# First self attention: values of a head's end together, pieces in three banks, one maximum step behind each pair of score products

### What does this kernel compute?

```python
xq, xk, xv = (jnp.einsum('bsh,oh->bso', x, w) for w in (wq, wk, wv))
xq, xk, xv = (t.reshape(bsz, 16, seqlen, 64) for t in (xq, xk, xv))
scores = jax.nn.softmax(jnp.einsum('bhid,bhjd->bhij', xq, xk) * SCALE, axis=-1)
out = jnp.einsum('bhij,bhjd->bhid', scores, xv)
out = jnp.einsum('bso,ho->bsh', out.reshape(bsz, seqlen, 1024), wo)
x = _layernorm(x + out)
```

### What was edited?

Each score block is split in two halves (`scores(..., 0)` and `scores(..., 1)`), and a maximum step stands behind each half, where two stood behind the whole block. The last four value steps of a head stand in one row, followed by `take_out` and `max_rows`; the pieces of the head's end come behind them, in psM, psX[1], psX[0] and psM. Place "1" stays behind the second pair and ahead of two value steps; "2" moves behind the two value steps of the third pair, with "2b", now in psX[1], right behind it. A piece in a psX bank waits for all reductions (mxr) and for the rows of maxima (mb). The V pieces go from (2, 3b), (2, 3c), (2, 3d), (3, 1) to (2, 3b), (2, 3c), (3, 3), (3, 3b), T from (3, 2) to (3, 3d). A second counter, ma, counts what ScalarE alone takes out (T, V).

```diff
@@ -369,9 +369,9 @@
                       (2, "1"), (2, "2"), (2, "2b")]
             slots = dict(zip(places, qk, strict=True))
             slots[0, "3"] = slots[2, "3"] = ("O",)
-            for n, place in enumerate(((2, "3b"), (2, "3c"), (2, "3d"), (3, "1"))):
+            for n, place in enumerate(((2, "3b"), (2, "3c"), (3, "3"), (3, "3b"))):
                 slots[place] = ("V", n // 2, n % 2)
-            slots[3, "2"] = ("T",)
+            slots[3, "3d"] = ("T",)
             return slots
 
         SLOTS = task_list()
@@ -393,12 +393,14 @@
                 w.wait(f"a{b}", w.at(f"a{b}", 8 * 16))
                 w.wait(f"b{b}", w.at(f"b{b}", 4 * 16))
 
-        def misc(w, what, G, buf, more=True, bank=None, back=0):
+        def misc(w, what, G, buf, more=True, bank=None, back=(0, 0)):
 
             kind = what[0]
             ps = psM if bank is None else bank
             if w.on("tensor"):
-                w.wait("md", w.at("md", back))
+                w.wait("md", w.at("md", back[0]))
+                w.wait("ma", w.at("ma", back[1]))
                 if kind == "T":
                     w.wait("x", w.at("x"))
                     for cc in range(2):
@@ -435,7 +437,7 @@
             if kind == "T":
                 if w.on("scalar"):
                     w.wait("mi", w.at("mi"))
-                    w.eng.activation(xT[:, :, :].rearrange("p a b -> p (a b)"), ps[:, :], ACT.Copy).then_inc(sems["md"], 1)
+                    w.eng.activation(xT[:, :, :].rearrange("p a b -> p (a b)"), ps[:, :], ACT.Copy).then_inc(sems["ma"], 1)
             elif kind in "QK":
                 hi, lo = (qhi, qlo) if kind == "Q" else (khi, klo)
                 c = what[1]
@@ -461,7 +463,7 @@
                 if w.on("scalar"):
                     w.wait("bv", w.at("bv"))
                     w.wait("mi", w.at("mi"))
-                    w.eng.activation(vg[:, tt, c2 * 512:(c2 + 1) * 512], ps[:, :], ACT.Copy).then_inc(sems["md"], 1)
+                    w.eng.activation(vg[:, tt, c2 * 512:(c2 + 1) * 512], ps[:, :], ACT.Copy).then_inc(sems["ma"], 1)
             elif kind == "S":
                 if w.on("vector"):
                     w.wait("mi", w.at("mi"))
@@ -481,7 +483,7 @@
                 else:
                     w.inc("dv")
                 w.inc("var")
-            w.inc("md")
+            w.inc("ma" if kind in "TV" else "md")
 
         def root(w, buf):
 
@@ -526,7 +528,7 @@
         def build_v(w, j, b):
             if w.on("sync"):
 
-                w.waits(("md", w.at("md")), ("pv", w.at("pv", 1)))
+                w.waits(("ma", w.at("ma")), ("pv", w.at("pv", 1)))
                 tt, half = j // 2, j % 2
                 for c2 in range(2):
                     w.eng.dma_start(vd[c2 * HD:(c2 + 1) * HD, b, :, :],
@@ -534,15 +536,17 @@
                                     .rearrange("p (k d) -> p k d", d=HD)).then_inc(sems["bv"], 16)
             w.inc("bv", 2 * 16)
 
-        def largest(w, i, b):
+        def largest(w, i, b, back=(0, 0)):
 
             u, half = i // 2, i % 2
             if w.on("tensor"):
                 if i == 0:
                     w.wait(f"a{b}", w.at(f"a{b}"))
                     w.wait("mb", w.at("mb"))
-                if i == 1:
-                    w.wait("md", w.at("md", 1))
+                if i in (0, 13):
+                    w.wait("md", w.at("md", back[0]))
+                    w.wait("ma", w.at("ma", back[1]))
                 w.wait("mxr", w.at("mxr", 1))
                 w.eng.matmul(psX[:, half, :], qA[:, b, u * P:(u + 1) * P], kA[:, b, half * 512:(half + 1) * 512],
                              start=True, stop=True).then_inc(sems["mx"], 1)
@@ -573,20 +577,24 @@
                 w.inc("dv", 2)
             w.inc("mb")
 
-        def scores(w, kc, b):
+        def scores(w, kc, b, a):
 
             half = kc % 2
             if w.on("tensor"):
-                if kc == 0:
-                    w.wait(f"b{b}", w.at(f"b{b}"))
-                w.wait("e", w.at("e", 1))
-                for a, q in ((0, 0), (0, 1), (1, 0), (1, 1)):
-                    if kc == 0 and a == 1 and q == 0:
-                        w.wait("mb", w.at("mb"))
-                    kt, qt = (kB, qB) if a else (kA, qA)
+                if a == 0:
+                    if kc == 0:
+                        w.wait(f"b{b}", w.at(f"b{b}"))
+                    w.wait("e", w.at("e", 1))
+                elif kc == 0:
+                    w.wait("mb", w.at("mb"))
+                kt, qt = (kB, qB) if a else (kA, qA)
+                for q in range(2):
                     last = w.eng.matmul(psS[:, half, q, :], kt[:, b, kc * P:(kc + 1) * P], qt[:, b, q * 512:(q + 1) * 512],
                                         start=a == 0, stop=a == 1)
-                last.then_inc(sems["s"], 1)
+                if a:
+                    last.then_inc(sems["s"], 1)
+            if a == 0:
+                return
             w.inc("s")
             n = w.count.get("e", 0) % RING
             if w.on("scalar"):
@@ -661,56 +669,61 @@
                 more = not (last and j == GH - 1)
                 b, nb = j % 2, (j + 1) % 2
                 old = not (first and j == 0)
-                def steps(kc):
-
+                def step(i):
                     if more:
-                        largest(w, 2 * kc, nb)
-                        largest(w, 2 * kc + 1, nb)
-
-                def piece(where, bank=None, back=0):
+                        before = SLOTS.get(((j - 1) % GH, "3d")) if i == 0 else None
+                        largest(w, i, nb, back=(int(before is not None and before[0] in "QK"), int(before == ("T",))))
+                def piece(where, bank=None, under=(0, 0)):
                     task = SLOTS.get((j, where))
-                    if task is None:
-                        return
+                    if task is None or (last and task[0] != "O") or (not old and task[0] == "O"):
+                        return under
                     if task[0] == "O":
-                        if old:
-                            misc(w, task, G - (j == 0), 1 if j == 0 else 0)
-                    elif not last:
+                        misc(w, task, G - (j == 0), 1 if j == 0 else 0)
+                    else:
+                        if bank is not None and w.on("tensor"):
+                            w.wait("mxr", w.at("mxr"))
+                            w.wait("mb", w.at("mb"))
                         ahead = 2 if task[0] == "T" else 1
-                        misc(w, task, G + ahead, (G + ahead) % 2, bank=bank, back=back)
+                        misc(w, task, G + ahead, (G + ahead) % 2, bank=bank, back=under)
+                    return (under[0], under[1] + 1) if task[0] in "TV" else (under[0] + 1, under[1])
 
                 for p in range(KC // 2):
                     for kc in (2 * p, 2 * p + 1):
-                        scores(w, kc, b)
+                        scores(w, kc, b, 0)
+                        step(2 * kc)
+                        scores(w, kc, b, 1)
                         add_up(w, kc, j % 2)
                         if kc == 2 and j % 2 == 1 and not (first and j == 1):
                             norm_out(w, G - (j == 1), 1 if j == 1 else 0)
                         if kc == KC - 1 and not (last and j >= 2):
                             build(w, (G + (j + 2) // GH) % 2, (j + 2) % GH, b)
-                        steps(kc)
+                        step(2 * kc + 1)
                         if old and kc == 4:
                             turn_back(w)
                         if old and kc == 5:
                             divide(w, (j - 1) % GH)
+                    if p == 1:
+                        piece("1")
                     if p in (1, 2):
-                        piece(f"{p}")
                         values(w, 2 * p - 2, b)
                         values(w, 2 * p - 1, b)
                         if p == 1 and old:
                             misc(w, ("S",), G, (j + 1) % 2)
                         if p == 1 and more:
                             build_v(w, (j + 1) % GH, nb)
-                        piece(f"{p}b")
-                piece("3")
-                values(w, KC - 4, b)
+                    if p == 2:
+                        piece("2b", bank=psX[:, 1, :], under=piece("2"))
+                for kc in range(KC - 4, KC):
+                    values(w, kc, b)
+                take_out(w)
                 if more:
                     max_rows(w, nb)
-                values(w, KC - 3, b)
-                piece("3b")
-                values(w, KC - 2, b)
-                piece("3c", bank=psX[:, 1, :], back=1)
-                values(w, KC - 1, b)
-                take_out(w)
-                piece("3d", back=1)
+                first_d, first_a = under = piece("3")
+                under = piece("3b", bank=psX[:, 1, :], under=under)
+                under = piece("3c", bank=psX[:, 0, :], under=under)
+                piece("3d", under=(under[0] - first_d, under[1] - first_a))
```

(7 more changed lines are left out.)

### Where does the old version spend its time?

How to read it: one execution, slowest core, us unless ns; L and a number is a source line. 1 busy time by engine, 2 the same in 40 slices (tenths; PEclk the granted TensorE clock), 3 DMA queues, 4 the chain that set the end, 5 groups by cost and what they waited for, 6 DMA issues and landing times. The chain is left out here.

```text
span 3232.0 us, 41332 instructions
## 1 busy us (share of the span) xinstructions
PE 2859.8 (88%) x11637; PEld 1640.6 (51%) x11637; DVE 1613.0 (50%) x3266; ACT 1164.3 (36%) x1622; POOL 1673.9 (52%) x1418
## 2 busy tenths in 40 slices
PE   8999999999999999999999968882899288689786
PEld 4555555555555555555555533431899144334354
DVE  4555555555555555555555534662111555357853
ACT  2333334333434343333333423441111233245334
POOL 2666666656656666666566652224776502312343
PEclk9999999999999999999999989996899589799898
DMA  4222332332233323232233310003777200000143
GB/s 130 64 71 69 76 73 55 76 73 68 62 73 76 70 58 76 67 73 67 66 73 76 72 60 28 2 2 117 238 248 226 75 1 0 27 2 9 24 125 96
DMA packets 151406, 237.95 MB, mean 74 GB/s; under 512 B 30198, under 2 KB 75550, under 8 KB 151326
## 3 DMA queue, kind: packets, MB, share of 16 engines
q1 hardware_dynamic: 126510, 166.81, 20.8%
q0 software_dynamic: 20864, 64.06, 6.5%
q10 hardware_dynamic: 3952, 6.08, 0.5%
HBM read 89.52 MB, written 29.38 MB: 37 GB/s over the span
## 5 line engine op out<-in xcount | busy, mean ns | idle before, releaser
L612 POOL TENSOR_TENSOR a_total<-a_total,a_pr 128x1024 f32<-128x1024 f32 x384 | 906.5, 2361 | 144.9 <-ACT a_pr L596 122.5
L552 DVE TENSOR_REDUCE a_nmax<-a_psX 128x1 f32<-128x512 f32 x1024 | 656.9, 683 | 324.6 <-PE a_psX L547 299.3
L596 ACT ACTIVATE a_pr<-a_psS 128x1024 f32<-128x1024 f32 x512 | 524.6, 1025 | 461.7 <-PE a_psS L587 395.8
L624 PE MATMUL a_psO<-a_pr,a_vd 128*64 128x512 f32 x2048 | 515.6, 609 | 0.0
L612 POOL TENSOR_TENSOR a_total<-a_pr 128x1024 f32<-128x1024 f32 x64 | 153.4, 2396 | 542.5 <-ACT a_pr L596 542.5
L547 PE MATMUL a_psX<-a_kA,a_qA 128*128 128x512 f32 x1024 | 392.8, 426 | 22.9 <-DMA a_kA<-a_klo 19.6
L587 PE MATMUL a_psS<-a_qA,a_kA 128*128 128x512 f32 x1024 | 351.0, 424 | 0.2 <-ACT a_pr L596 0.2
L587 PE MATMUL a_psS<-a_qB,a_kB 128*128 128x512 f32 x1024 | 320.2, 394 | 0.2 <-DVE a_qB L569 0.2
L547 PEld LDWEIGHTS a_psX<-a_kA,a_qA 128*128 128x128 f32 x1024 | 192.7, 188 | 183.0 <-DVE a_nmax L552 117.6
L587 PEld LDWEIGHTS a_psS<-a_qA,a_kA 128*128 128x128 f32 x1024 | 185.1, 189 | 114.9 <-issue 88.3
L624 PEld LDWEIGHTS a_psO<-a_pr,a_vd 128*64 128x64 f32 x2048 | 116.3, 135 | 217.5 <-issue 207.5
(11 more groups left out here) (353 smaller groups left out, 4078.7 us busy)
## 6 DMA issues: line engine op xcount, KB each, us to landing
a_qA<-a_qhi SPq DMA_DIRECT2D x256, 128.0 KB, 2.3
a_kA<-a_khi SPq DMA_DIRECT2D x128, 128.0 KB, 2.3
a_kA<-a_klo SPq DMA_DIRECT2D x128, 128.0 KB, 2.3
a_kB<-a_khi SPq DMA_DIRECT2D x128, 128.0 KB, 2.3
a_qB<-a_qlo SPq DMA_DIRECT2D x128, 128.0 KB, 2.3
a_vd<-a_vg SPq DMA_DIRECT2D x128, 128.0 KB, 2.3
sorted_in<-g_zero SPq DMA_DIRECT2D x4, 1280.0 KB
e_xg<-sorted_in SPq DMA_DIRECT2D x40, 128.0 KB, 4.1
```

What stands on the lines that cost most here:

```text
L552: w.eng.tensor_reduce(nmax[:, half, u:u + 1], psX[:, half, :], AX.X, ALU.max, negate=True)\
L596: w.eng.activation(pr[:, n, :], psS[:, half, :, :].rearrange("p a b -> p (a b)"), ACT.Exp, scale=SCALE)\
L612: w.eng.tensor_tensor(total[:, buf, :], first, pr[:, n, :], ALU.add).then_inc(sems["ad"], 1)
L624: last = w.eng.matmul(psO[q * HD:(q + 1) * HD, :], vd[:, b, kc, :], pr[:, n, q * 512:(q + 1) * 512], start=kc == 0, stop=kc == KC - 1)
```

### How fast was the old version?

| What | Value |
|---|---|
| time, median of 3 runs | 3234.26 us (3228.73 to 3235.66) |
| the profiled execution | 3234.05 us |
| its span | 3232.0 us |
| TensorE matmul busy over the span | 2859.8 us, 88% |
| TensorE, 1000 to 1500 us (in this stage) | busy 494.75 of 500 us, granted clock 1.00 |
| VectorE, the same stretch | 268.41 us |
| ScalarE, the same stretch | 191.85 us |
| GpSimd, the same stretch | 313.03 us |

### Did it help?

New time over old: 0.9737, so faster.

The kernel takes 3148.94 us after the change (median of 8 runs, 3145.09 to 3154.53) against 3234.71 us before, measured beside it: a ratio of 0.9737, 95% interval 0.9727 to 0.9748, or 86 us less. That lies within the range and within 2 us of the forecast.

What follows compares the result with a forecast made beforehand. TensorE's own schedule in the first self attention was taken to set the end. Terms of 70 + 20 + 20 - 23 us, a gain of some 87 us, led to 3150 us, range 3125 to 3190.

Steps and rivals of the forecast that it cites:

- The wait for VectorE's reductions: At two maximum products after a pair's second score block: 0.29 us should go, four times a head, 64 heads, about 70 us.
- the wait of the piece for psX: Head's end: first psX piece waits for the row of maxima, 23 us in all; behind the third pair: nothing.
- Four value steps in one row: At a head's end: 2 x 1.94 us instead of 4 x 1.08 us, 0.4 us in three heads of four, about 20 us.
- The waits for the rows of maxima: New wait at a head's end: 1.1 us behind a Q or K piece, 0.3 us behind a V piece, 23 us.
- The DMA wait at the first maximum product: 19.6 us in all, should go because the last head of a group ends with three pieces covering the loads.
- The forecast rival: Reductions still pace the maximum steps, the 70 us don't appear; 58 us against 40 us, about 3252 us; slower given 0.06.

### Why was the prediction right?

The total was right, 3150 forecast and 3148.94 us measured, because one term too large and one too small cancelled. The main cause of the gain is what was named: TensorE, which sets the end in this stage, spends less time in waits and in restarts that its busy rows hide. Three parts of the change carry it, and each was taken back alone: without the interleaved maximum steps the changed kernel took 3189.92 us (41 us more), with the head's end in its old order 3168.01 us (19 us more), with V and T at their old places 3194.86 us (46 us more).

- The wait for VectorE's reductions at the second maximum product of every other block, forecast to bring 70 us by its removal: the wait is gone (0.23 us per product instead of 0.74 us for two), but the net is 41 us. The step that failed is the term itself: 0.29 us was multiplied with all four pairs of a head, and two of the products now wait for something else. In three heads of four the fourteenth of a head's 16 maximum products waits for the Q or K piece that VectorE is still taking out of the same bank (until 1017.90 us, the product starts at 1017.96), and the fourth pair gains nothing (3.28 us with, 3.32 us without interleaving); in the last head of a group, without such a piece, it gains 0.27 us. The first product of a head waits in the same way for the pieces of the head's end: 0.17 us are lost there in three heads of four, and some 0.5 us in the last, where V pieces stand in psX. These two places make up some 28 of the 29 us that are missing. The prediction looked at the wait of the piece for psX, and not at the wait of the next maximum product for the piece.
- Four value steps in one row, forecast 20 us: the value products take 23 us less (from 1.01 to 0.90 us a step), as forecast. Missed were 32 us in the pieces and the rows of maxima that stood between the value steps, and had lost about 0.1 us at each change from or to the values' 64 weight columns. With the waits and the late restarts that come with it, the new order brings 19 us net.
- The waits for the rows of maxima, forecast 23 us: some 21 us, 1.07 us behind a K piece and 0.2 us behind a V piece. Right in kind and nearly in size. Not foreseen were the waits for V pieces in psX, 5 us.
- The DMA wait at the first maximum product, forecast to fall by 20 us: from 19.6 to 2.2 us. Right, but the forecast put the worth of moving the V and T pieces too low. It is not 20 us: without the move the other two parts drive that wait to 45.2 us, and TensorE runs at half its clock behind 8 of 16 waits. The interleaving alone, put into the kernel before, shows the same: it won only 16 us (3218.40 us), since the DMA wait grew from 19.6 to 36.3 us and TensorE ran at half its clock behind 11 of 16 waits.
- The forecast rival, that VectorE still paces the maximum steps, did not occur: outside the places named a maximum product takes 0.23 us to the next row, or 0.33 us where value products follow it.

The whole of the gain can be read from the two traces by adding up, in the first stage, the time from the start of each TensorE product to the start of the next, with idle time taken out and listed by itself. Score and maximum products take 38 us less (767.8 instead of 805.5 us), value products 23 us less (462.2 instead of 485.3 us), the pieces and the rows of maxima 32 us less (438.5 instead of 470.1 us). The DMA wait is 17 us shorter, and 26 us of waits are new. 38 + 23 + 32 + 17 - 26 = 84 us is the whole difference of the stage. That the sum of the forecast came so near is luck in part: 29 us too much for the interleaving, and 32 us in the pieces that it did not count. The three parts aren't independent: taken back one by one they add up to 106 us.

### What carries over to other kernels?

On an engine that is busy throughout, read the distances from start to start, not the busy share: the waits here lay inside busy rows, and the version with no idle slice at all was slower than the one with 4 us idle in 300. Before work is speeded up ahead of a wait for loads, ask what covers the loads; here the pieces at the head's end were worth as much as 46 us because the other parts had taken the cover away. A bank that is lent to other work has to be followed in both directions: who waits to write it, and who waits to have it back.

### What did the hardware show that was not expected?

The clock of TensorE fell to its lower level behind quite short waits. With the interleaving alone it stood at 1.00 up to a DMA wait of 2.31 us and at 0.50 (1.2 instead of 2.4 GHz) for the stretch 1091.0 to 1093.5 us behind it, and was back at 1.00 in the stretch from 1094.3 us on; two products then took 0.85 us from start to start instead of 0.46. In the kernel before, waits of 0.9 to 1.5 us never brought it down; with V and T at their old places it fell behind 8 of the 16 waits and stayed up behind the others, and waits of 2.85 us are found on both sides (before the product at 507.76 us, and before the one at 1079.58 us). So the length of the wait alone doesn't decide, and what does was not tried. The Trainium skill, "TensorE: Matmul & The Clock Gate", section "HAM oscillation", describes DMA waits between bursts of products after which the next burst starts at the lower clock; the trace of the interleaving alone agrees, with 11 of 16 waits.

A change between products of 128 weight columns and value products of 64 costs TensorE about 0.1 us each way. At the change a load starts together with its product (both at 1028.82 us), while between products of 128 columns it can start 0.23 us ahead. Not every change of columns does this: in the changed kernel a load of 128 columns behind a product of 8 starts 0.11 us ahead (1107.33 against 1107.44 us). The same page of the Trainium skill, section "Architectural detail", says that TensorE can pull weight loads ahead of products in flight; the trace agrees for products of one kind (1025.04 against 1025.27 us) and not across the change to or from 64 columns. Why these changes differ was not tested: the value products also run in pairs, one for each half of psO, and that could be the reason as well.
